# Graph and expert layers on eight cores: the first FFN's expert mask moved from TensorE to VectorE, with new load and program orders

**Profiler page.** The page is one execution under the profiler, slowest core; times in us unless marked ns, Lnnn a source line. Parts: engine busy times, 40 slices in busy tenths (PEclk is TensorE's granted clock), DMA queues, the critical chain, the costliest instruction groups (busy, mean ns, idle before and its releaser), DMA issues.

```text
span 129.7 us, 2472 instructions; the slowest of 8 cores (127.1 to 129.7 us)
## 1 busy us (share of the span) xinstructions
PE 120.8 (93%) x900; PEld 109.6 (84%) x901; DVE 80.9 (62%) x338; ACT 64.8 (50%) x118; POOL 20.7 (16%) x41
## 2 busy tenths in 40 slices
PE   5689776999999999999999999999999999999991
PEld 2178556989999997999998979998999999999990
DVE  0726979639879567729888637639947665333342
ACT  4031432068835456832877459994652662446420
POOL 5301242742002320002340200000400200000000
PEclk9999998599999999999999999999999999999999
DMA  3889999910000000000000000000000110000002
GB/s 104 229 162 289 334 309 316 316 66 0 0 5 0 0 3 5 0 0 3 0 5 0 0 0 0 5 0 0 0 0 0 45 44 0 0 0 5 0 0 81
DMA packets 3035, 7.53 MB, mean 58 GB/s; under 512 B 464, under 2 KB 1744, under 8 KB 2768
## 3 DMA queue, kind: packets, MB, share of 16 engines
q1 hardware_dynamic: 2736, 7.12, 18.2%
q10 hardware_dynamic: 288, 0.26, 0.6%
HBM read 6.86 MB, written 0.52 MB: 57 GB/s over the span
## 4 chain that ended last, share of the span: by engine, by line
PE 80%; DMA 10%; SPq 6%; issue 1%; ACT 0%; DVE 0%; DVEq 0%; ACTq 0%
PE wide_a L450 11%; PE wide_b L450 11%; DMA adj_b<-in_adj 10%; PE up L327 10%; PE up L329 9%; PE up L328 9%; SPq L220 6%; PE wide_b L434 6%; PE wide_a L434 6%; PE wide_b L371 4%; PE wide_b L492 3%; PE wide_a L492 3%; PE up L423 3%; PE wide_a L477 1%; PE up L450 1%; PE wide_b L477 1%
## 5 line engine op out<-in xcount | busy, mean ns | idle before, releaser
L789 ACT ACTIVATE hid<-up,later 128x256 f32<-128x256 f32 (+1 forms) x64 | 36.2, 579 | 32.4 <-PE up L329 21.7
L450 PEld LDWEIGHTS wide_a<-raw_dn,hid 128*128 128x128 f32 x128 | 16.3, 192 | 1.3 <-issue 0.5
L450 PE MATMUL wide_a<-raw_dn,hid 128*128 128x128 f32 x128 | 17.0, 276 | 0.0
L450 PEld LDWEIGHTS wide_b<-raw_dn,hid 128*128 128x128 f32 x120 | 15.5, 191 | 1.2 <-issue 0.2
L1104 DVE SCALAR_TENSOR_TENSOR xs_b<-wide_b,wsel_b,xs_b 128x128 f32<-128x128 f32 x30 | 8.5, 344 | 12.2 <-PE wide_b L450 12.2
L450 PE MATMUL wide_b<-raw_dn,hid 128*128 128x128 f32 x120 | 16.0, 276 | 0.0
L1104 DVE SCALAR_TENSOR_TENSOR xs_a<-wide_a,wsel_a,xs_a 128x128 f32<-128x128 f32 x32 | 9.1, 344 | 6.5 <-PE wide_a L450 6.5
L273 POOL TENSOR_TENSOR rstd_a<-var_a,half 128x2 f32<-128x2 f32 x8 | 6.8, 844 | 33.3 <-DVE var_a L946 33.1
L273 POOL TENSOR_TENSOR rstd_b<-var_b,half 128x2 f32<-128x2 f32 x8 | 6.1, 763 | 36.6 <-DVE var_b L946 36.6
L434 PE MATMUL wide_b<-raw_0dn,hid 128*128 128x128 f32 x64 | 9.9, 278 | 0.0
L434 PE MATMUL wide_a<-raw_0dn,hid 128*128 128x128 f32 x64 | 9.9, 278 | 0.0
(11 more groups left out here) (228 smaller groups left out, 256.3 us busy)
## 6 DMA issues: line engine op xcount, KB each, us to landing
adj_a<-in_adj SPq DMA_DIRECT2D x2, 512.0 KB, 7.4
adj_b<-in_adj SPq DMA_DIRECT2D x2, 512.0 KB, 11.5
raw_up<-in_w1up SPq DMA_DIRECT2D x1, 1024.0 KB, 15.5
raw_dn<-in_w1dn SPq DMA_DIRECT2D x1, 1024.0 KB, 18.1
raw_0up<-in_w0up SPq DMA_DIRECT2D x1, 512.0 KB, 9.9
raw_0dn<-in_w0dn SPq DMA_DIRECT2D x1, 512.0 KB, 9.9
later<-in_later SPq DMA_DIRECT2D x1, 471.0 KB, 13.1
consts<-in_consts SPq DMA_DIRECT2D x1, 288.0 KB, 8.8
```

Source lines behind the costliest of these rows:

```text
L450: return mm(summed_in(g, u // PER_E1, t), hid[:, n % HELD, at], raw_dn[:, u * D:(u + 1) * D], start=start, stop=stop, skip_group_check=True)
L789: act(hid[:, n % HELD, at], up[n % 2][:, at], func, bias=col(bias, u, u + 1)).then_inc(hid_ok, 1)
```

**Starting point.**

- median of 3 runs: 129.25 us
- profiled execution, slowest core: 129.7 us span
- cores in that execution: 127.1 to 129.7 us
- TensorE busy: 120.8 us, 93%
- VectorE busy: 80.9 us, 62%
- ScalarE busy: 64.8 us, 50%
- GpSimd busy: 20.7 us, 16%
- chain that ended last: TensorE 80%, DMA 10%, issue of DMAs 6%
- packets under 2 KB: 1744 of 3035

**Reference program.**

```python
x = x + _L0_gnn_ref(_layernorm(x), adj, weight, bias)             # row-normalised adjacency, relu
x = x + _L0_ffn_ref(_layernorm(x), router_w, router_b, W1, b1, W2, b2)
x = x + _L1_gnn_ref(_layernorm(x), adj, nodemask, W, b, a1, a2, att_b)  # sigmoid attention over adj
x = x + _L1_ffn_ref(_layernorm(x), gamma, beta, Wr, br, W1, b1, W2, b2) # 8 experts of 256, top 2, gelu

def _L0_ffn_ref(x, router_w, router_b, W1, b1, W2, b2):          # 32 experts of 32 hidden
    logits = xf @ router_w.T + router_b
    idx = jnp.argmax(logits, axis=-1)                            # one expert for each node
    h = jax.nn.relu(jnp.einsum('nd,ndh->nh', xf, jnp.take(W1, idx, axis=0)) + jnp.take(b1, idx, axis=0))
    return jax.nn.relu(jnp.einsum('nh,nhd->nd', h, jnp.take(W2, idx, axis=0)) + jnp.take(b2, idx, axis=0))
```

**Modification.**

`take_out` is dropped, with its constants. In its place TensorE writes, once for each half graph, the number of each node's expert to all partitions (`expert_ids`), ScalarE copies it to SBUF (`experts0`), and VectorE multiplies each K unit's hidden tile by the comparison of that number with the row's own expert (`mask_v`), in place, before the down products. The rounding rest of the second FFN's up weights is taken on GpSimd, not on VectorE; that of the first is cut in two. Both graphs' x are loaded first; adjacency is loaded in halves by destination and not by source, graph b's ahead of the first down weights; the programs of all engines are ordered anew.

```diff
+W0_CUTS = 2
+CUT0 = E0 * H0 // W0_CUTS
+CUT0_UNITS = C0N // W0_CUTS
...
-        CHOICE_N = (1 + C0N) * P
-        consts = sb("consts", [P, CHOICE_N], BF16)
-        ident_b = consts[:, 0:P]
-        off_w = [consts[:, (1 + c) * P:(2 + c) * P] for c in range(C0N)]
+        choices = sb("choices", [P, P], BF16)
+        ident_b = choices[:, :]
...
+        expert_of = both("expert_of", [P, N], BF16)
...
         def load_adj(eng, g, h):
-            at = slice(h * HT, (h + 1) * HT)
-            load(eng, adj[g][:, at], adj_d[g][:, at], adj_in[h][g])
+            at = slice(h * HN, (h + 1) * HN)
+            load(eng, adj[g][:, :, at], adj_d[g][:, :, at], adj_in[h][g])
 
 
         @block.sync
         def _(eng):
             load_x(eng, A, 0)
             load_x(eng, A, 1)
+            load_x(eng, B, 0)
+            load_x(eng, B, 1)
             load_adj(eng, A, 0)
             load_adj(eng, A, 1)
-            load_x(eng, B, 0)
-            load_x(eng, B, 1)
             load(eng, raw_0up[:, :], w0up_d, w0up_in)
             load(eng, later[:, 0:EARLY_N], later_d[:, 0:EARLY_N], early_in)
-            load(eng, consts[:, :], consts_d[:, 0:CHOICE_N], choice_in)
-            load(eng, raw_0dn[:, :], w0dn_d, w0dn_in)
+            load(eng, choices[:, :], consts_d[:, 0:P], choice_in)
             load_adj(eng, B, 0)
             load_adj(eng, B, 1)
+            load(eng, raw_0dn[:, :], w0dn_d, w0dn_in)
             load(eng, later[:, EARLY_N:], later_d[:, EARLY_N:], later_in)
             load(eng, raw_up[:, :], w1up_d, w1up_in)
             load(eng, raw_dn[:, :], w1dn_d, w1dn_in)
...
+            eng.iota(numb[:, :], pattern=[[0, P]], base=0, channel_multiplier=1,
+                     allow_small_or_imprecise_dtypes=True).then_inc(numbers_ok, 1)
+            for r in range(P // H0):
+                eng.wait_ge(numbers_ok, r + 1)
+                eng.iota(unit_expert[r * H0:(r + 1) * H0, :], pattern=[[P // H0, C0N]], base=r, channel_multiplier=0,
+                         allow_small_or_imprecise_dtypes=True).then_inc(numbers_ok, 1)
+            eng.wait_ge(numbers_ok, NUMBERS)
...
+            def up1_rest(c):
+
+                at = slice(c * CUT, (c + 1) * CUT)
+                eng.wait_ge(w1up_hi, c + 1)
+                eng.tensor_tensor(w1up[1][:, at], raw_up[:, at], w1up[0][:, at].bitcast(F32), ALU.subtract
+                                ).then_inc(w1up_ok, 1)
...
             bias_parts("b20", b20)
+            inv_std(1, B, 0)
+            inv_std(1, B, 1)
             bias_parts("b21", b21)
-            inv_std(1, B, 0)
             inv_std(2, A, 0)
-            inv_std(1, B, 1)
             inv_std(2, A, 1)
+            up1_rest(0)
             inv_std(3, A, 0)
             inv_std(3, A, 1)
+            up1_rest(1)
             inv_std(2, B, 0)
             ratio(A)
+            up1_rest(2)
             inv_std(2, B, 1)
+            up1_rest(3)
             inv_std(3, B, 0)
             inv_std(3, B, 1)
             ratio(B)
...
-            def gather0(g, part):
+            def gather0(g, h):
 
                 need("pool_set", pool_set, POOL_SET)
-                need(f"ysb_ok{g}", ysb_ok[g], min(part + 1, HALVES))
-                need(f"adj_in{g}{min(part, 1)}", adj_in[min(part, 1)][g], 16)
-                sources = (range(0, HT), range(HT, NT), range(NT))[part]
-                for t in range(HT) if part < 2 else range(HT, NT):
-                    for k in sources:
+                need(f"ysb_ok{g}", ysb_ok[g], HALVES)
+                eng.wait_ge(adj_in[h][g], 16)
+                for t in range(h * HT, (h + 1) * HT):
+                    for k in range(NT):
                         last = mm(tiles[g][:, t, 0:D + 1], adj[g][:, k, t * P:(t + 1) * P], vals[g][:, k, :],
                                   start=(k == 0 and t % HT == 0), stop=(k == NT - 1), skip_group_check=True)
-                if part:
-                    last.then_inc(agg0_ps[g], 1)
+                last.then_inc(agg0_ps[g], 1)
...
-                    need("w0up_ok", w0up_ok, 1)
+                    need("w0up_ok", w0up_ok, u // CUT0_UNITS + 1)
                 else:
                     need(f"xt_lo{g}", xt_lo[g], 2 * HALVES)
                     need("w1up_ok", w1up_ok, u // CUT_UNITS + 1)
                 w = w0up if kind == "K" else w1up
                 last = three(up[n % 2][:, at], [w[:, u * P:(u + 1) * P] for w in w],
-                             [x[g][:, at] for x in (xt_h, xt_l)], True, kind == "F")
-                if kind == "F":
-                    last.then_inc(up_ps, 1)
-
-            def take_out(n):
-
-                _, g, u, h = UNITS[n]
-                at = part_of(n)[0]
+                             [x[g][:, at] for x in (xt_h, xt_l)], True, True)
+                last.then_inc(up_ps, 1)
+
+            def expert_ids(g, h):
+
+                need("numbers_ok", numbers_ok, NUMBERS)
                 need(f"sel0_t_ok{g}", sel0_t_ok[g], h + 1)
-                mm(up[n % 2][:, at], off_w[u], sel0_t[g][:, at], start=False, stop=True).then_inc(up_ps, 1)
+                mm(spot(g, h)[:, 0:HN], numb[0:E0, :], sel0_t[g][0:E0, HALF[h]], start=True, stop=True).then_inc(ids_ps[g], 1)
 
             def down0(n):
 
                 _, g, u, h = UNITS[n]
                 need("w0dn_in", w0dn_in, 16)
-                need("hid_ok", hid_ok, n + 1)
+                need("masked_v", masked_v, n + 1)
...
-            keep_warm(10)
+            keep_warm(13)
             turn(0, A, 0)
             keep_warm(1)
             turn(0, A, 1)
             project0(A, 0)
+            project0(A, 1)
             project_own(A)
-            project0(A, 1)
             gather0(A, 0)
+            turn(0, B, 0)
+            turn(0, B, 1)
             gather0(A, 1)
-            gather0(A, 2)
-            turn(0, B, 0)
-            keep_warm(1)
+            project_own(B)
             project0(B, 0)
-            turn(0, B, 1)
-            keep_warm(1)
+            turn(1, A, 0)
             project0(B, 1)
-            project_own(B)
-            turn(1, A, 0)
+            route0(A, 0)
             gather0(B, 0)
-            route0(A, 0)
             gather0(B, 1)
-            gather0(B, 2)
             turn_choice0(A, 0)
+            turn(1, A, 1)
+            expert_ids(A, 0)
             up_products(0)
             up_products(1)
-            take_out(0)
-            take_out(1)
-            score_weights()
             up_products(2)
-            turn(1, A, 1)
-            take_out(2)
             up_products(3)
             down0(0)
-            take_out(3)
...
+            def experts0(g, h):
+                eng.wait_ge(ids_ps[g], h + 1)
+                act(expert_of[g][:, HALF[h]], spot(g, h)[:, 0:HN], ACT.Copy).then_inc(ids_ok[g], 1)
...
+            def mask_v(n):
+
+                _, g, u, h = UNITS[n]
+                at = part_of(n)[0]
+                need("numbers_ok", numbers_ok, NUMBERS)
+                need(f"ids_ok{g}", ids_ok[g], h + 1)
+                eng.wait_ge(hid_ok, n + 1)
+                v.scalar_tensor_tensor(hid[:, n % HELD, at], expert_of[g][:, at], unit_expert[:, u:u + 1],
+                                       hid[:, n % HELD, at], ALU.is_equal, ALU.mult).then_inc(masked_v, 1)
...
-            def up0_rest():
-
-                eng.wait_ge(w0up_hi, 1)
-                v.tensor_tensor(w0up[1][:, :], raw_0up[:, :], w0up[0][:, :].bitcast(F32), ALU.subtract
+            def up0_rest(c):
+
+                at = slice(c * CUT0, (c + 1) * CUT0)
+                eng.wait_ge(w0up_hi, c + 1)
+                v.tensor_tensor(w0up[1][:, at], raw_0up[:, at], w0up[0][:, at].bitcast(F32), ALU.subtract
                                  ).then_inc(w0up_ok, 1)
-
-            def up1_rest(c):
-
-                at = slice(c * CUT, (c + 1) * CUT)
-                eng.wait_ge(w1up_hi, c + 1)
-                v.tensor_tensor(w1up[1][:, at], raw_up[:, at], w1up[0][:, at].bitcast(F32), ALU.subtract
-                                ).then_inc(w1up_ok, 1)
...
+            up0_rest(0)
+            own(B)
+            best_one(A, 0)
+            aggregated(B, 0)
+            normed(1, A, 1)
             lo(1, A, 0)
-            best_one(A, 0)
-            square_mask()
-            own(B)
-            normed(1, A, 1)
-            score_weights()
-            aggregated(B, 0)
             layer_stats(1, B, 0)
+            up0_rest(1)
+            mask_v(0)
+            aggregated(B, 1)
+            normed(1, B, 0)
+            mask_v(1)
+            mask_v(2)
+            lo(1, A, 1)
             best_one(A, 1)
-            normed(1, B, 0)
-            lo(1, A, 1)
-            up1_rest(0)
-            up1_rest(1)
-            up1_rest(2)
+            mask_v(3)
+            mask_v(4)
+            mask_v(5)
+            mask_v(6)
+            mask_v(7)
+            layer_stats(1, B, 1)
+            mask_v(8)
+            mask_v(9)
+            best_one(B, 0)
+            mask_v(10)
+            normed(1, B, 1)
+            after_ffn0(A, 0)
```

(290 more changed lines are left out.)

48 lines of the change are left out of this document (18 added, 30 removed).

**Forecast.** The prediction took a transfer, then a TensorE full to the end, as the bound: 129.25 - 1.5 (loads) - 1 (clock) - 3.3 (TensorE products) + 2 (new waits) = 125.5 us, range 122.5 to 129.5.

**Effect.** Change in run time: +1.4%.

The kernel got slower: 131.35 us median (131.12 to 131.88) against 129.25 us, a ratio of 1.014 with a 95% interval of 1.011 to 1.017 (the two medians by themselves would give 1.016). The forecast was 125.5 us, with a range of 122.5 to 129.5.

The account below looks back on a forecast made before the run.

Parts of the forecast that it names:

- 2.6 us of relief for VectorE: First FFN: VectorE sheds about 2.6 us by giving the splitting of the second FFN's weights to GpSimd.
- a queue of scale factors: On GpSimd: its scale factors queue behind the moved splits; counted within the 2 us of new TensorE waits.
- a charge of 2 us for all new waits: TensorE waits 2 us more, as VectorE stays nearly full, down products wait for another engine and scale factors queue.
- The mask products taken off TensorE: On TensorE: 32 mask products of 256 columns go, 0.12 us each, 3.8 us in all.
- what the expert-number products give back: On TensorE: four new expert-number products cost 0.5 us, leaving 3.3 us of the 3.8 gained.
- The masks on VectorE: First FFN: 32 products add 13.5 us to VectorE, bringing it to 41.5 us against 38.3 that TensorE needs.
- The strongest rival of the prediction: VectorE limits the first FFN and smaller pieces eat the transfer's gain: about 131 us; slower by over 0.5% had chance 0.13.
- The start of the program: Graph b's adjacency transfer, then TensorE, is the path; loading it earlier gains 1.5 us, an unsagging clock another 1.
- a clock that does not sag: Graph b's first aggregation, run at a granted clock of 0.70, regains another 1 us if the clock does not sag.

**Why the prediction was wrong.**

The prediction was faster, 125.5 us; the kernel came out slower, at 131.35.

**The step that failed** is the one on GpSimd. It took the split of the second FFN's up weights, once on GpSimd, as 2.6 us of relief for VectorE, with a queue of scale factors behind it as the only price, inside a charge of 2 us for all new waits. But a split there runs 1.27 to 1.41 us, and for as long as it runs a VectorE instruction that comes in behind it stands still. Four splits cost VectorE 1.01, 1.04, 1.09 and 0.96 us, more than the 2.7 us that it needs to do them itself.

**The main cause of the slowdown is this move.** As changed, the kernel took 131.35 us, a ratio of 1.014 to before; with the splits back on VectorE and all else as changed 129.01 us, a ratio of 0.993; with them left out 128.64 us, a ratio of 0.992. The two percent between 1.014 and 0.993 are 2.7 us, more than the whole loss of 1.8. Put alone into the kernel before, the move cost 3.1 us (133.01 us, ratio 1.024), with VectorE 63% busy.

TensorE shows the loss as two holes, on all eight cores, and with the splits left out or back on VectorE both are gone. The first is a matter of where the split stands, and not of VectorE being full: GpSimd's program has it directly behind the scale factor (`rstd`) for which a norm on VectorE is waiting. The factor releases the norm and the split starts in the same tenth of a microsecond, the norm's product is held for about 1 us, and TensorE, whose next instruction in order is the turn of that norm, waits 0.82 us, to 44.5 us. With the move alone, VectorE 63% busy, it waits 0.59 us at the same place.

The second, of 1.22 us ahead of the turn at 72.9 us, takes the masks as well. The second and third split hold a mask and `part_a` for 1.04 and 1.09 us, both on VectorE's way to that norm. By the medians of the cores the norm is done 6.8 us behind the first FFN's last down product, 4.8 with the splits left out, and 5.6 with the masks left out instead; TensorE gets there at 5.6 in all three. So with the masks and no splits, or with the splits and no masks, nothing waits there.

That VectorE waits fits what the Trainium skill says ("SBUF — State Buffer", section "Who interferes with whom"): VectorE and GpSimd share a pair of ports that one of them holds for a whole instruction; a VectorE instruction with two SBUF inputs contends for it with a GpSimd instruction that reads SBUF, one in a two-port mode with any, and the one that issues later waits. The traces agree: a norm's product and a cast, from SBUF to SBUF, took 1349 for 339 ns and 1165 for 210 ns, `part_a`, with two SBUF inputs, 1280 for 190 ns, always as the later of the two (whether the first two ran in a two-port mode no row shows), while the four maxima that met a split ran in 0.37 us as ever. "Perfetto Trace Analysis" of the Trainium skill, section "Optimizing Scalar/DVE Operations", warns that offloading between those two engines might not help; here it cost 2.7 us.

**The mask products taken off TensorE** were put at 3.8 us, 3.3 with what the expert-number products give back. Left out of the kernel before, with nothing in their place, they gave 2.1 us (127.55 us, ratio 0.984): right in kind, but little over half. Each was put at 0.12 us; in one core's trace of before (core 6) the next instruction of TensorE starts 0.09 us behind a mask product in the mean, 2.9 us for the 32. Without them TensorE's idle time rose from 0.2 to 0.6 us. The remaining 0.4 us is open.

**The masks on VectorE** were forecast to bring it to 41.5 us in the first FFN, nearly full, and new waits of TensorE were charged with 2 us. From 27.0 to 68.6 us VectorE had 38.8 of 41.6 us, of which the first two splits held 2.05. TensorE's idle time did rise by 2.3 us, near the 2 charged, but that is luck: with all masks in place and the splits left out it was 0.5 us in all, for 0.2 before. The strongest rival of the prediction, 131 us with VectorE as the limit, met the time but not the cause. With the masks left out of the changed kernel it still took 130.18 us (ratio 1.005, for 1.014 with them), and those 1.2 us are the second hole.

**The start of the program** is the second step that failed. The prediction took a transfer, graph b's adjacency, as the path there, and priced 1.5 us for loading it earlier and 1 us for a clock that does not sag. Both were read from the one core of the profiled execution that had them: it waited 1.1 us for the adjacency and then ran from 20 to 25 us at a granted clock of 0.70. On the seven others that clock was 1.00, the last product of b's aggregation started at 23.7 us in the median and not at 26.1, and the adjacency was not in the chain, which went through the load of x, the norms and then TensorE's own products. The transfer did move, and b's aggregation ended 1.6 us earlier after the change, but the first up product started only 0.6 us earlier. With the loads alone the kernel took 130.39 us, a ratio of 1.004, and the chain there goes through VectorE's first graph layer and expert choice, which don't wait for b's adjacency.

Of the clock, something was there to be regained: in 13 other executions of the kernel before, 23 of 104 cores had a mean granted clock under 0.99, and took 127.6 us for the others' 127.2; in the four of the changed kernel no core had. That is some tenths of a microsecond, not 1.

**The sum.** By the medians of the cores' spans the change cost 1.1 us where a gain of 3.8 was forecast, 4.9 us apart. The splits are 2.6 of these: with them left out, the way from the first up to the last down product is 99.4 us for 102.1. The start is 1.9: 2.5 us were forecast for loads and clock, and 0.6 came. The products and the masks together are the other 0.4: forecast was a gain of 1.3 us, the 3.3 less the 2 charged for waits, and with the splits left out it is 0.9. With the splits back on VectorE the kernel's 129.01 us would have been inside the range, though still far above the 125.5. The new program orders were not tried by themselves.

**What to carry to other kernels.**

Before moving work from VectorE to GpSimd, ask what VectorE will want to do while it runs: a long GpSimd instruction that reads SBUF can hold VectorE for its whole length, so it doesn't belong directly behind a small GpSimd result for which VectorE is waiting. Two places look safer, but no run here tried them: where VectorE waits anyway, and where it reads from PSUM. A hold that VectorE can absorb in one kernel becomes a wait of TensorE once VectorE is filled with other work. Look at one engine's single records in order of time, since a mean of 544 ns hides one of 1518. And set the page of the slowest core beside the other cores before pricing anything from it.

**What the runs showed of the hardware.**

A GpSimd split of 128x512 took 1.27 to 1.41 us where VectorE took 0.68, and it stretched a VectorE product of 128x32 from 190 to 1280 ns: the held instruction pays for the length of GpSimd's, not for its own size. In the changed kernel the four held instructions end 0.05 to 0.28 us after their split, and the next ones run at full pace. Beside the maxima, one more instruction that met a split wasn't held: a sum of an operand in PSUM and one in SBUF took 191 ns. A mask of 128x256 with a bf16 operand took 480 ns by its record, but five in a row started 0.40 us apart, so 32 of them hold the engine for 12.7 us, where the page's groups add up to 15.1 with the held one.
